# The last pass of a two-layer convolution kernel: a new order of instructions, and work on two images at a time

### What is the reference?

```python
def _gn(v, G=32, eps=1e-05):            # mean and variance of each image, per group of 4 channels
    ...
x = x + _L0_conv_ref(_gn(x), L0_conv_W_weight)
x = x + _L1_conv_ref(_gn(x), L1_conv_weight, L1_conv_bias, L1_conv_delta, L1_conv_coded)

# L0: per pixel, softmax weights for 4 heads x 5 taps; each output is a sum over the
#     frame itself and the four frames before it
w_logits = jnp.einsum('tbc,oc->tbo', xt, W_weight).reshape(T, B, H, K)
weights = jax.nn.softmax(w_logits, axis=-1)
out = jnp.einsum('tbhrk,tbhk->tbhr', win, weights).reshape(T, B, c)

# L1: quantise each group of 16 channels by its step, then a 3x3 convolution with bias
x_q = _group_fake_quant(x, delta, coded)
out = jax.lax.conv_general_dilated(x_q, weight, window_strides=(1, 1), padding=((1, 1), (1, 1)),
                                   dimension_numbers=('NCHW', 'OIHW', 'NCHW'))
out = out + bias[None, :, None, None]
```

### What was edited?

The last pass (c = 7) leaves the loops of TensorE, GpSimd and VectorE and is written out behind them together with what follows it. Three things differ. The sums of chunk 6 are taken between the first two products of chunk 7, and its moments come after 5 more matmuls of the convolution and ahead of the spread of tap 3, which is followed by 13 matmuls of chunk 5's convolution, as the spread of tap 4 is by 14. For chunk 7, the last two adds, the statistics, the moments, the variance and the scaling are made for images 0 and 1 and then for images 2 and 3. The adds of images 2 and 3 go to GpSimd, those of images 0 and 1 stay on VectorE. What the convolution computes is the same, and so is the number of its matmuls.

The diff without the new semaphore's declaration and without the special cases of chunk 7 that it takes out of shared functions:

```diff
             else:
                 m = conv_ps[c % 2][:, 0:2 * HB]
             return m.rearrange("p (i m) -> p i m", m=2)
+
+        def last_moments_ps(q):
+
+            return mom2_ps[:, 4 * q:4 * q + 4].rearrange("p (i m) -> p i m", m=2)
 
...
                                           parts[c % 2][:, h, 2 * p:2 * p + 2].rearrange("p i s r -> p (i s r)"),
                                           ident[0:HPX, 0:HPX])
                 mm.then_inc(turned, 1)
+
+            def last_moments(q):
+
+                pe.wait_ge(ve_ready[1], CH - 1 + q)
+                pe.wait_ge(stats_ready[1], q + 1)
+                s = st[1][1][:, 2 * q:2 * q + 2]
+                pe.matmul(last_moments_ps(q), avg[:], s[:, :, 1:3], start=True, stop=False)
+                pe.matmul(last_moments_ps(q), avg[:], s[:, :, 4:6], start=False, stop=True).then_inc(mom_ready[1], 1)
...
             turn_logits(1)
             pe.wait_ge(fits_ready, 1)
             pe.matmul(fits_ps, q_fits[:], q_fits[:], start=True, stop=True).then_inc(fits_ps_ready, 1)
-            for c in range(CH):
+            for c in range(CH - 1):
 
                 spread_tap(c, 2)
                 if c == 0:
                     is_general = pe.value_load(general[:], min_val=0, max_val=1)
                 if c == 1:
                     keep_warm(4)
-            convolve(CH - 2, 0, 18)
-            moments(1, CH - 1)
-            convolve(CH - 2, 18, CONV)
+            spread_tap(CH - 1, 2)
+            convolve(CH - 3, 0, 5)
+            moments(1, CH - 2)
+            convolve(CH - 3, 5, 9)
+            spread_tap(CH - 1, 3)
+            convolve(CH - 3, 9, 22)
+            spread_tap(CH - 1, 4)
+            convolve(CH - 3, 22, CONV)
+            convolve(CH - 2, 0, 15)
+            last_moments(0)
+            convolve(CH - 2, 15, 29)
+            last_moments(1)
+            convolve(CH - 2, 29, CONV)
             convolve(CH - 1, 0, CONV)
 
 
...
 
                 if not exists(c):
                     return
-                if pair == 0:
+                if c == CH - 1:
+                    act.wait_ge(affine_ready[1], c + pair + 1)
+                elif pair == 0:
                     act.wait_ge(affine_ready[1], c + 1)
                 if c >= 2:
...
                 if g == 0:
                     pool.tensor_tensor(std[c][:], ve[0][i][:], rstd[0][i][:], ALU.mult).then_inc(std_ready, 1)
 
+            def last_affine(q):
+
+                n, i = CH + q, slice(2 * q, 2 * q + 2)
+                pool.wait_ge(ve_ready[1], n)
+                pool.tensor_tensor(rstd[1][1][:, i], ve[1][1][:, i], neg_half[:, i], ALU.pow).then_inc(rstd_ready[1], 1)
+                pool.wait_ge(rstd_ready[1], n)
+                if q == 0:
+                    pool.wait_ge(u_ready, 2 * (CH - 2))
+                pool.tensor_tensor(scl2[1][:, i], rstd[1][1][:, i], rstep4[:, i], ALU.mult).then_inc(scl_ready, 1)
+                pool.wait_ge(scl_ready, n)
+                pool.tensor_tensor(sh[1][1][:, i], nm[1][1][:, i], scl2[1][:, i], ALU.mult).then_inc(affine_ready[1], 1)
+
+            def last_pair_add(n):
+
+                c, j = CH - 1, NTAP[1] - 2 + n
+                pool.wait_ge(prod_ready, tap_count(c, j) + n)
+                if n == 0:
+                    pool.wait_ge(added, add_count(c, j - 1))
+                else:
+                    pool.wait_ge(pair_added, 1)
+                xs = cols(x1_sb, c, 2, PAIR)
+                pool.tensor_tensor(xs, xs, prod[1][j][:, PAIR:CW], ALU.add).then_inc(pair_added, 1)
+
...
                     add_tap(c, 0)
                     affine(1, c - 1)
                     add_tap(c, 2)
+            add_tap(CH - 2, 3)
+            add_tap(CH - 1, 1)
+            affine(1, CH - 2)
+            add_tap(CH - 1, 2)
+            last_pair_add(0)
+            last_pair_add(1)
+            last_affine(0)
             add_y(CH - 3, 1)
-            affine(1, CH - 1)
+            last_affine(1)
 
 
...
                     for i in range(HB):
                         op = dve.scalar_tensor_tensor(dst[:, i, :], tap_buffer(c, j)[:, i, 0:PX], std[c][:, i:i + 1],
                                                       frames[:, i, :], ALU.add, ALU.mult)
+                        if c == CH - 1 and i == 1:
+                            op.then_inc(prod_ready, 1)
                 op.then_inc(prod_ready, 1)
 
-            def add_tail():
-
-                c, j = CH - 1, NTAP[1] - 1
+            def first_pair_adds():
+
+                c, j, pair = CH - 1, NTAP[1] - 1, slice(0, PAIR)
                 dve.wait_ge(prod_ready, tap_count(c, j))
-                dve.tensor_tensor(prod[1][j][:], prod[1][j][:], prod[1][j - 1][:], ALU.add).then_inc(tail_added, 1)
+                dve.tensor_tensor(prod[1][j][:, pair], prod[1][j][:, pair], prod[1][j - 1][:, pair],
+                                  ALU.add).then_inc(tail_added, 1)
                 dve.wait_ge(tail_added, 1)
                 dve.wait_ge(added, add_count(c, j - 2))
-                dve.tensor_tensor(cols(x1_sb, c), cols(x1_sb, c), prod[1][j][:], ALU.add).then_inc(tail_added, 1)
+                xs = cols(x1_sb, c, 0, PAIR)
+                dve.tensor_tensor(xs, xs, prod[1][j][:, pair], ALU.add).then_inc(tail_added, 1)
+
+            def last_statistics(q):
+
+                i, s, r = slice(2 * q, 2 * q + 2), st[1][1], sq[1][1]
+                if q == 0:
+                    dve.wait_ge(tail_added, 2)
+                else:
+                    dve.wait_ge(pair_added, 2)
+                for n in range(2 * q, 2 * q + 2):
+                    op = dve.bn_stats(s[:, n, :], cols(x1_sb, CH - 1, n, PX))
+                op.then_inc(bn_done[1], 1)
+                dve.wait_ge(bn_done[1], q + 1)
+                dve.tensor_tensor(r[:, i], s[:, i, 1:5:3], s[:, i, 1:5:3], ALU.mult).then_inc(sq_ready[1], 1)
+                dve.wait_ge(sq_ready[1], q + 1)
+                dve.scalar_tensor_tensor(s[:, i, 2:6:3], s[:, i, 2:6:3], 2.0 / PX, r[:, i], ALU.mult,
+                                         ALU.add).then_inc(stats_ready[1], 1)
+
+            def last_variance(q):
+
+                n, i, m = CH + q, slice(2 * q, 2 * q + 2), last_moments_ps(q)
+                dve.wait_ge(mom_ready[1], n)
+                dve.tensor_scalar(nm[1][1][:, i], m[:, :, 0], -1.0, None, ALU.mult).then_inc(nm_ready[1], 1)
+                dve.wait_ge(nm_ready[1], n)
+                dve.tensor_tensor(nmsq[1][1][:, i], m[:, :, 0], nm[1][1][:, i], ALU.mult).then_inc(nmsq_ready[1], 1)
+                dve.wait_ge(nmsq_ready[1], n)
+                dve.scalar_tensor_tensor(ve[1][1][:, i], nmsq[1][1][:, i], EPS, m[:, :, 1], ALU.add,
+                                         ALU.add).then_inc(ve_ready[1], 1)
 
...
             mean_squares(0, AHEAD)
             dve.wait_ge(general_ready, 1)
             is_general = dve.value_load(general[:], min_val=0, max_val=1)
-            for c in range(1, CH):
+            for c in range(1, CH - 1):
                 product(c, 0)
                 quantise(c - 2, 1, is_general)
                 negative_mean(0, c + AHEAD - 1)
                 if c == 1:
                     low_weights()
                 quantise(c - 1, 0, is_general)
+            product(CH - 1, 0)
+            image_sums(CH - 2)
+            product(CH - 1, 1)
+            quantise(CH - 3, 1, is_general)
+            negative_mean(1, CH - 2)
+            negative_square(1, CH - 2)
+            variance(1, CH - 2)
+            finish(CH - 4, 1)
+            product(CH - 1, 2)
+            product(CH - 1, 3)
+            finish(CH - 3, 0)
+            product(CH - 1, 4)
+            quantise(CH - 2, 0, is_general)
+            first_pair_adds()
+            last_statistics(0)
             quantise(CH - 2, 1, is_general)
-            add_tail()
-            statistics(1, CH - 1)
-            squared_means(1, CH - 1)
-            mean_squares(1, CH - 1)
+            last_variance(0)
+            last_statistics(1)
             finish(CH - 2, 0)
-            negative_mean(1, CH - 1)
-            negative_square(1, CH - 1)
-            variance(1, CH - 1)
+            last_variance(1)
             quantise(CH - 1, 0, is_general)
             quantise(CH - 1, 1, is_general)
             finish(CH - 2, 1)
```

More of the change, by code:

```diff
@@ L175, in build @@
         conv_ready, y_taken, y_added = sem("conv_ready"), sem("y_taken"), sem("y_added")
-        finished = sem("finished")
+        finished, pair_added = sem("finished"), sem("pair_added")
         stored = sem("stored")
@@ L214, in moments_ps @@
         def moments_ps(g, c):
-            if g == 1 and c < CH - 1:
+            if g == 1:
                 return mom2_ps.rearrange("p (m i) -> p i m", m=2)
@@ L284, in moments @@
                     return
-                pe.wait_ge(stats_ready[g], 1 if g else c + 1)
+                pe.wait_ge(stats_ready[g], c + 1)
                 s = st[g][c % depth[g]]
@@ L720, in statistics @@
                     return
[L721 to L724, removed]
```

(7 more changed lines are left out.)

### What did one profiled run look like?

The page is one execution under the profiler, slowest core; times in us unless marked ns, Lnnn a source line. Parts: engine busy times, 40 slices in busy tenths (PEclk is TensorE's granted clock), DMA queues, the critical chain, the costliest instruction groups (busy, mean ns, idle before and its releaser), DMA issues.

```text
span 123.6 us, 2022 instructions
## 1 busy us (share of the span) xinstructions
PE 105.2 (85%) x600; PEld 84.3 (68%) x600; DVE 94.4 (76%) x277; ACT 57.7 (47%) x171; POOL 67.3 (54%) x95
## 2 busy tenths in 40 slices
PE   1898799599886798975998999899998998589980
PEld 1795657358655585764777967677885897489970
DVE  0866879838999995899979949999957988943321
ACT  0416683556654294466466783846638016006000
POOL 6056407507389967272999960599983667030000
PEclk9999985555999999999999999999999999976999
DMA  3799640000000000120020121010021202120112
GB/s 101 200 311 337 166 120 3 0 5 0 3 0 0 3 5 30 35 68 0 10 60 0 65 70 65 0 56 14 5 81 48 70 0 65 65 70 0 65 65 65
DMA packets 9179, 7.19 MB, mean 58 GB/s; under 512 B 826, under 2 KB 9038, under 8 KB 9166
## 3 DMA queue, kind: packets, MB, share of 16 engines
q1 hardware_dynamic: 8720, 7.01, 18.2%
q10 hardware_dynamic: 446, 0.01, 0.2%
HBM read 3.81 MB, written 3.21 MB: 57 GB/s over the span
## 4 chain that ended last, share of the span: by engine, by line
POOL 32%; DVE 26%; PE 23%; issue 12%; ACT 3%; DVEq 0%; POOLq 0%
POOL x_sb L676 20%; PE conv_ps L354 10%; POOL rstd L653 7%; DVE st L726 4%; DVE prod L834 3%; ACT u L564 2%; PE tap_ps L344 2%; DVE x_sb L838 2%; PE tap_ps L369 2%; DVE x_sb L883 2%; DVE q L872 2%; PE turn_ps L324 2%; POOL x_sb L685 2%; DVE prod L846 1%; PE front_ps L299 1%
## 5 line engine op out<-in xcount | busy, mean ns | idle before, releaser
L354 PE MATMUL conv_ps<-q,w_hi 128*128 128x364 f32 (+1 forms) x144 | 51.5, 358 | 0.5 <-DVE q L872 0.5
L354 PE MATMUL conv_ps<-q,w_lo 128*128 128x364 f32 (+1 forms) x144 | 49.4, 344 | 0.0
L676 POOL TENSOR_TENSOR x_sb<-x_sb,prod 128x784 f32<-128x784 f32 (+3 forms) x26 | 39.4, 1517 | 9.6 <-DVE prod L834 7.5
L653 POOL TENSOR_TENSOR rstd<-ve,neg_half 128x4 f32<-128x4 f32 x16 | 16.3, 1017 | 30.8 <-DVE ve L771 30.7
L354 PEld LDWEIGHTS conv_ps<-q,w_hi 128*128 128x128 f32 x144 | 28.0, 195 | 4.1 <-issue 3.1
L354 PEld LDWEIGHTS conv_ps<-q,w_lo 128*128 128x128 f32 x144 | 28.1, 195 | 0.9 <-issue 0.6
L564 ACT ACTIVATE u<-x_sb,sh,scl 128x196 f32<-128x196 f32 x32 | 15.8, 560 | 14.8 <-POOL sh L663 14.8
L344 PE MATMUL tap_ps<-rows,sel 64*128 64x392 f32 (+1 forms) x64 | 17.1, 469 | 6.2 <-DVE prod L834 3.9
L834 DVE TENSOR_TENSOR prod<-g_sb,tap_ps 128x784 f32<-128x784 f32 (+3 forms) x24 | 18.1, 756 | 0.3 <-PE tap_ps L344 0.3
L479 ACT ACTIVATE g_sb<-x_sb,sh,rstd 128x196 f32<-128x196 f32 x32 | 15.1, 541 | 4.6 <-POOL sh L663 4.6
L344 PEld LDWEIGHTS tap_ps<-rows,sel 64*128 64x128 f32 x64 | 7.3, 199 | 13.9 <-DVE prod L834 5.3
(11 more groups left out here) (91 smaller groups left out, 126.6 us busy)
## 6 DMA issues: line engine op xcount, KB each, us to landing
x_sb<-in_x_dram SPq DMA_DIRECT2D x8, 392.0 KB, 3.9
out_dram<-x_sb SPq DMA_DIRECT2D x16, 196.0 KB, 2.3
wc_raw<-in_L_conv_weight_dram SPq DMA_DIRECT2D x1, 576.0 KB, 5.7
wd_raw<-in_L_conv_W_weight_dram ACTq DMA_DIRECT2D x1, 10.0 KB
delta_sb<-in_L_conv_delta_dram ACTq DMA_DIRECT2D x1, 0.5 KB
coded_sb<-in_L_conv_coded_dram ACTq DMA_DIRECT2D x1, 0.5 KB
bias_sb<-in_L_conv_bias_dram ACTq DMA_DIRECT2D x1, 0.5 KB
```

The costliest lines, as they stand in the source:

```text
L354: return pe.matmul(o, weights[:, dy * KS + dx, :], q[:, pair, r0 + dy - 1:r1 + dy - 1, c0 + 2 * (dx - 1):c1 + 2 * (dx - 1)], **flags)
L653: pool.tensor_tensor(s[:], ve[g][i][:], neg_half[:], ALU.pow).then_inc(rstd_ready[g], 1)
L676: pool.tensor_tensor(xs, xs, prod[c % 2][j][:, f * PX:CW], ALU.add).then_inc(added, 1)
```

### How long did it take before?

| what | value |
|---|---|
| device time, median of 3 runs | 125.02 us (124.57 to 126.5) |
| the profiled execution's own time | 125.34 us |
| its span in the trace | 123.6 us |
| TensorE matmuls busy | 105.2 us (85%) |
| VectorE busy | 94.4 us (76%) |
| GpSimd busy | 67.3 us (54%) |
| ScalarE busy | 57.7 us (47%) |
| granted TensorE clock, mean | 0.931 |

### What happened to the run time?

Faster: a run takes 2.0% less time than it did.

| | before | after |
|---|---|---|
| device time, median (10 runs each) | 125.58 us (124.57 to 128.94) | 123.64 us (121.81 to 124.85) |
| ratio after / before | | 0.9796, 95% interval 0.9727 to 0.9864 |
| the profiled execution's own time | 125.34 us | 122.58 us |
| its span | 123.6 us | 120.8 us |
| TensorE busy | 105.2 us | 104.4 us |

The account below looks back on a forecast made before the run. From pass 7 on, TensorE's stalls and clock were taken to set the end. Stall 2.0, quantised pair 0.5 and clock 1.7, less 0.6 for extra moment matmuls, gave 3.6 us off: 121.4 us, range 120.3 to 123.3.

Parts of the forecast that it names:

- A faster kernel by over 2%: Whole kernel: predicted 121.4 us; chances 0.77 for faster by over 2%, 0.20 for within 2%, 0.03 for slower.
- the clock's term: Last 54 matmuls on TensorE: 10.75 us would become 9.0 without the stall, counted as 1.7 us off.
- The stall of 2.0 us: TensorE's wait for statistics ahead of chunk 7's moments: claimed to vanish, counted as 2.0 us off.
- The first pair's statistics: Chunk 7's first image pair: statistics to end near 104.8, moments near 105.6, neither pair's to be waited for.
- the way to no gain: VectorE and GpSimd delay each other's adds, TensorE still waits over 1 us, clock falls again; time near 124.8 us.
- The mean of chunk 6: Pass 7: with earlier sums and moments after 5 matmuls, the mean comes near 97.1 instead of 99.31.
- its scaling: Chunk 6's scaling, before which GpSimd stood idle 1.13 us: placed near 100.0.
- chunk 6's first pair: First matmul of chunk 6's convolution: its 0.52 us wait for the quantised pair disappears, counted as 0.5 us off.
- The second pair of moment matmuls: Extra TensorE work for chunk 7's moments by image pairs: a cost of 0.6 us, subtracted from the gain.
- The few tenths allowed for the last pair near 113 us: Last pair's convolution needs chunk 6 finished and its own pair quantised; little slack, a few tenths allowed.

### Why was the prediction right in its direction and too large?

**Main cause.** The kernel is faster because the first quantised pair of the last chunk reaches TensorE 2.72 us sooner, counted from the first product of the last pass (16.83 instead of 19.55 us). The last 36 matmuls start with it, and the stretch from that product to the last matmul shrinks by 2.80 us, from 26.24 to 23.44 us. Of the 2.72 us, 1.86 are the earlier start of chunk 7's last adds (8.44 instead of 10.30 us), 0.33 the shorter time until their end and 0.53 the statistics of two images instead of four; from the first moments to the rounded pair both kernels take 4.67 us. TensorE's own work ahead of those 36 matmuls shrank with it: in the changed kernel its last matmul of chunk 6 ended at 110.86 and the pair came at 110.87 us. In all eight kernels that were traced, the end came 6.4 to 6.7 us behind that pair, whatever the stall and the clock did.

**The direction.** A faster kernel by over 2% was the likeliest case, with 3.6 us off, a ratio of 121.4 / 125.02 = 0.971. Measured was 0.9796 (0.9727 to 0.9864): faster, but by 70% of that, and with an interval that reaches to both sides of 2%. The median itself, 123.64 us, lies 0.3 us above the range's upper end, beside a kernel before that took 125.58 us in the same comparison, 0.56 us more than the one the forecast started from.

**The step that failed: the clock's term.** The forecast took TensorE's stalls and clock as what sets the end, and added 1.7 us for the clock that would not fall. The clock did hold, but holding it is not worth 1.7 us of its own. With the kernel before kept as it was, but with 8 matmuls nobody reads in the stall, the clock stayed at 1.00 and the stretch shrank by 0.25 us only, because TensorE then waited 1.0 us for chunk 7's first pair, which came at 19.55 us as before. The slow clock had mostly filled time in which TensorE would have waited anyway. The slow matmuls and the pair's chain (moments, variance, power, scale, scaling, rounding) ran side by side, and the forecast counted only one of them. In the kernel before, that chain takes from the mean at 109.36 to 113.41 us, and the 18 matmuls beside it would take 3.0 us at full clock. Even on TensorE's own list the 1.7 us were too many: from the first to the last of these 18 it took 4.43 us, and 2.96 us in a kernel in which only GpSimd's add of y was put last and whose clock held, so 1.47 us.

What the held clock is worth in the changed kernel is open. There the pair comes 2.72 us sooner and meets TensorE just as it has finished chunk 6, so by these times a slow clock could hardly have hidden there as it did before; no run has the new pass and a slow clock. Nor is it sure that the clock holds in every execution: near 58 us of the span the same wait of TensorE, 1.4 us, was followed by a fall to 0.50 in four of the eight traces and by none in the other four. The 0.25 us are its worth beside the old, later pair.

**The stall of 2.0 us.** TensorE's wait ahead of chunk 7's first moments was to vanish and shrank by 1.5, to 0.48 us. The first pair's statistics were forecast for 104.8 and ended at 106.06 us. VectorE's half adds took 1.20 and 1.28 us beside GpSimd's half adds. With GpSimd's held back until VectorE's were done, they took 0.56 and 0.57 us, the wait was gone and the stretch shrank by 0.73 us more. The forecast had named this contention as the way to no gain, had read it from an add of VectorE that took 1.83 us beside GpSimd, and still left it out of its sum.

**What held.** The mean of chunk 6 came at 97.15 us (97.1 was forecast), its scaling at 100.27 (near 100.0), and TensorE no longer waited the 0.5 us for chunk 6's first pair. The second pair of moment matmuls cost 0.44 us (0.36 us, and 0.08 us more for the matmul behind it; 0.6 was forecast). The few tenths allowed for the last pair near 113 us came too: the last 36 matmuls, from the first one's start to VectorE's release, took 6.55 us instead of 6.32.

**How the parts share the gain.** With the new order of chunk 6 alone the stretch took 23.79 us, with the image pairs alone 23.86, with both 23.44. Both shorten the same chain up to chunk 7's first pair. The order starts the tail adds 1.39 us sooner and by its timing takes 0.87 us of contention out of them. With the pairs, the first pair's rounding no longer follows its own chain: it stands in VectorE's list behind the second pair's variance, whose moments stand behind 14 matmuls. The pair was scaled at 109.73 and its rounding began at 110.31 us. These sizes are from one trace each; the times of the whole kernels, two or three for each of the two parts, do not confirm them (ratios to the kernel before of 0.967 and 0.986).

### What carries over to other kernels?

Taking a stall or a slow clock off the busiest engine brings only what is left once the chain that runs beside it has been followed to its end: ask when the next input would arrive if the engine were never slow. Before an add is split between VectorE and GpSimd, look at whether both halves then run at the same time from the same kind of memory; here letting GpSimd's two halves wait cut VectorE's from 2.48 to 1.13 us, and that GpSimd's then ended 1.4 us later cost nothing, as the work behind them was not waited for. Where two changes shorten one chain, test each alone, as their gains don't add up.

### What did the runs show of the hardware?

In adds with both inputs in SBUF, VectorE and GpSimd took turns, and the one that started second waited. In the kernel before GpSimd's add of y began first, and VectorE's add beside it took 1.82 us instead of 0.96:

```profile
104.12 1.03 POOL L685 TENSOR_TENSOR x_sb<-x_sb,y 128x392 f32<-128x392 f32 x1 [0.77 <-ACT y L579]
...
104.16 1.82 DVE L846 TENSOR_TENSOR prod<-prod,prod 128x784 f32<-128x784 f32 x1
```

With only the order of chunk 6 changed it was the reverse: VectorE began at 105.33 and took 0.97 us, and GpSimd began at 105.39 and took 1.80 instead of 1.03. A product of VectorE with one operand in PSUM (`tap_ps`) took its usual 0.96 us in the kernel before, in the middle of a GpSimd add that ran from 96.91 to 98.78:

```profile
96.91 1.87 POOL L676 TENSOR_TENSOR x_sb<-x_sb,prod 128x784 f32<-128x784 f32 x1 [3.09 <-DVE prod L834]
...
97.62 0.96 DVE L834 TENSOR_TENSOR prod<-g_sb,tap_ps 128x784 f32<-128x784 f32 x1
```

The Trainium skill, "SBUF — State Buffer", section "Who interferes with whom", says that a VectorE instruction with two SBUF inputs contends with a GpSimd instruction that reads SBUF, that the port pair they share is an exclusive lock, and that the order of issue decides who blocks; outside the modes that use both port pairs, a VectorE instruction with at most one SBUF input does not contend. The traces agree: 1.82 instead of 0.96 us for VectorE as the second, 1.80 instead of 1.03 us for GpSimd as the second, and 0.96 us for the product with one SBUF input.

The granted clock fell after TensorE had waited 2.01 us in the kernel before, although its matmuls ran densely again from 109.18 us. It was 0.58 from 109.20 to 113.00 us and 0.51, the level of 1.2 GHz, from 109.80 on. It stayed at 1.00 after waits of 1.15, 0.48 and 0.47 us at the same place in three other kernels, and with the 2.01 us filled by 8 or 14 matmuls that nobody reads. These are single traces, and one further place warns against reading a rule off them. In all eight traces TensorE waits 1.38 us (1.37 in two) near 58 us of the span, where the program is the same. Behind this wait the clock stayed at 1.00 in four, the kernels before and after among them, and fell to 0.50 for 3 us and more in the other four. Two of them, each with the stretch from 60 to 62 us (us, busy of TensorE, its loads, VectorE, ScalarE, GpSimd, clock, DMA share, GB/s); first the kernel before, then that with only the order of chunk 6 changed:

```profile
58.28 0.44 PE L344 MATMUL tap_ps<-rows,sel 64*128 64x392 f32 x2 [1.38 <-DVE prod L834]
60.00:62.00 2.00, 2.00 (x19) 1.27 (x18) 2.00 (x7) 1.47 (x4) 1.92 (x3) 1.00 0.16 50
```

```profile
58.41 0.45 PE L344 MATMUL tap_ps<-rows,sel 64*128 64x392 f32 x2 [1.38 <-DVE prod L842]
60.00:62.00 2.00, 2.00 (x10) 1.82 (x8) 1.97 (x8) 0.85 (x3) 1.92 (x3) 0.50 0.09 28
```

So the same wait is followed by a fall in one execution and not in another, and the length of the wait alone does not decide it. That the clock fell behind the 2.01 us and never with that stall filled fits the stall as its occasion. How often it would fall there, and how often in the changed kernel, these traces do not show.
